# First cross attention: k and v projected ahead of the transposed P, and the sums of k at the head of VectorE's step

**Profiler page.** One profiled execution on the slowest core, in us unless ns is written; L12 is line 12 of the kernel. 1 busy time (PEld: TensorE's weight loads), 2 busy tenths in 40 slices (PEclk: granted clock), 3 DMA queues, 4 the chain that ended last, 5 costly groups with the idle time before them and its releaser, 6 DMA issues.

```text
span 1677.1 us, 38887 instructions
## 1 busy us (share of the span) xinstructions
PE 1495.3 (89%) x12442; PEld 1233.7 (74%) x12443; DVE 1259.7 (75%) x3064; ACT 1114.2 (66%) x2630; POOL 891.3 (53%) x789
## 2 busy tenths in 40 slices
PE   4888888888879997999995999999888999999888
PEld 3777777677767876777774888888676788888766
DVE  6888888888846557788884888888665677777766
ACT  4887777677735556777783777777532777777632
POOL 4667777677723104444423777777401777777500
PEclk9999999999979998899997999999999999999999
DMA  9700000000012322000000000000000000000000
GB/s 380 300 2 9 11 10 11 7 17 11 13 36 79 88 69 81 17 16 19 16 11 8 13 16 13 15 13 15 7 10 4 8 17 13 16 13 15 9 18 38
DMA packets 75548, 61.25 MB, mean 37 GB/s; under 512 B 40256, under 2 KB 61120, under 8 KB 74688
## 3 DMA queue, kind: packets, MB, share of 16 engines
q1 hardware_dynamic: 71360, 51.69, 9.5%
q0 software_dynamic: 4096, 8.40, 1.7%
HBM read 21.30 MB, written 30.41 MB: 31 GB/s over the span
## 4 chain that ended last, share of the span: by engine, by line
DVE 42%; PE 25%; ACT 18%; issue 9%; POOL 3%; DVEq 1%; DMA 1%; SPq 0%; ACTq 0%; POOLq 0%
ACT d_p L708 10%; DVE slot L1717 5%; DVE d_ss L1700 5%; DVE d_B L1708 4%; DVE d_A L1706 4%; PE slot L459 4%; ACT d_sq L1637 4%; PE slot L460 3%; PE slot L461 3%; PE slot L547 3%; PE slot L1836 3%; PE slot L1137 2%; DVE c_nm L1379 2%; DVE a_mx L728 2%; PE slot L623 2%
## 5 line engine op out<-in xcount | busy, mean ns | idle before, releaser
L1754 POOL TENSOR_TENSOR d_r<-d_vv,nhalf 128x16 f32<-128x16 f32 x64 | 186.1, 2908 | 211.4 <-DVE d_vv L1705 211.4
L993 POOL TENSOR_TENSOR rs<-mv,nhalf 128x1 f32 (+1 forms) x160 | 94.6, 591 | 267.8 <-DVE mv L988 198.7
L708 ACT ACTIVATE d_p<-slot,d_nm,d_r 128x128 f32<-128x128 f32 x512 | 185.9, 468 | 51.7 <-DVE d_nm L1721 51.7
L708 ACT ACTIVATE a_p<-slot,a_nm,a_rq 128x77 f32<-128x77 f32 x512 | 164.0, 429 | 36.5 <-DVE a_nm L732 36.5
L1700 DVE TENSOR_REDUCE d_ss<-d_sq 128x16 f32<-128x1024 f32 x64 | 78.1, 1220 | 98.8 <-ACT d_sq L1637 98.8
L1756 POOL TENSOR_TENSOR d_A<-d_A,d_B 128x1024 f32<-128x1024 f32 x64 | 151.3, 2364 | 0.0
L708 ACT ACTIVATE c_p<-slot,c_nm 128x77 f32<-128x77 f32 x512 | 117.9, 362 | 14.9 <-DVE c_nm L1379 14.7
L1621 PE MATMUL slot<-d_v,d_pT 128*128 128x65 f32 x1024 | 121.4, 272 | 0.0
L1621 PEld LDWEIGHTS slot<-d_v,d_pT 128*128 128x128 f32 x1024 | 119.6, 192 | 0.0
L1347 ACT ACTIVATE c_pT<-slot 77x1024 f32<-77x1024 f32 x64 | 67.7, 1058 | 44.8 <-PE slot L1271 44.7
L1048 POOL TENSOR_TENSOR a_rq<-a_vvq,nhalf 128x16 f32<-128x16 f32 x32 | 93.4, 2918 | 0.0
(11 more groups left out here) (283 smaller groups left out, 4569.9 us busy)
## 6 DMA issues: line engine op xcount, KB each, us to landing
routed<-zero SPq DMA_DIRECT2D x2, 9216.0 KB, 48.5
b_x<-routed SPq DMA_DIRECT2D x80, 64.0 KB, 1.8
answers<-b_y SPq DMA_DIRECT2D x40, 128.0 KB
X<-in_x SPq DMA_DIRECT2D x2, 1024.0 KB, 7.5
d_zx<-Z SPq DMA_DIRECT2D x64, 32.0 KB
H<-Z SPq DMA_DIRECT2D x64, 32.0 KB
out<-f_o SPq DMA_DIRECT2D x8, 256.0 KB, 2.0
d_zx<-Z SPq DMA_DIRECT2D x64, 31.8 KB
```

The costliest lines, as they stand in the source:

```text
L708: i = e.activation(t["p"][:, h, :], R[slot][:, k // nbank, nk * (k % nbank):nk * (k % nbank) + nk], ACT.Exp, bias=t["nm"][:, h:h + 1], sca ...
L993: return e.tensor_tensor(rs[:, bass.ds(b, 1)], mv[:, bass.ds(b, 1), 1:2].rearrange("p a b -> p (a b)"), nhalf[:, 0:1], ALU.pow)
L1754: e.tensor_tensor(t["r"][:, p, :], t["vv"][:, p, :], nhalf[:, 0:16], ALU.pow).then_inc(S("d_key"), 1)
```

**Old kernel.**

| what | value |
|---|---|
| median of 3 runs | 1672.63 us |
| the profiled execution's own time | 1678.92 us |
| its span | 1677.1 us |
| busy, whole span: PE, DVE, ACT, POOL | 89%, 75%, 66%, 53% |
| busy from 60 to 430 us (370 us of the first layer): PE | 322.02 us |
| the same: DVE | 323.46 us |
| the same: ACT | 284.23 us |
| the same: POOL | 258.33 us |
| q of the first and the last batch squared | 19.7 us, 441.7 us |

**Task.**

```python
def rmsnorm(x, w):
    var = jnp.mean(jnp.square(x), axis=-1, keepdims=True)
    return x * jax.lax.rsqrt(var + EPS) * w
# layer 1: H = 16 heads of q, HK = 4 of k and v, D = 64; inputs = context, latent = layernorm(x)
q = (latent @ wq.T).reshape(B, S_q, H, D)
k = (inputs @ wk.T).reshape(B, S_kv, HK, D)
v = (inputs @ wv.T).reshape(B, S_kv, HK, D)
q = rmsnorm(q, q_norm_w)
k = rmsnorm(k, k_norm_w)
...
scores = jnp.einsum('bkgqd,bksd->bkgqs', q, k)
attn = jax.nn.softmax(scores.astype(jnp.float32), axis=-1).astype(q.dtype)
out = jnp.einsum('bkgqs,bksd->bkgqd', attn, v)
...
x = x + out @ wo.T
# layer 2 begins: router on layernorm(x), 8 experts, the best 2 of each row
router_logits = x @ wg.T
topk_w, topk_idx = jax.lax.top_k(jax.nn.softmax(router_logits, axis=-1), 2)
```

**Change tried.** Three orders are changed; no operation is added or taken away. On TensorE, the projection of k and v of batch `it.b(1)` goes ahead of the transposes of P of batch `it.b(3)`, right behind the projection of q. On ScalarE, the copies of k and v go ahead of the copy of the first half of the transposed P. On VectorE, the sum of the squares of k, its scaling and the router's LayerNorm (`row_normed`) go ahead of the copy of the second half of the transposed P. GpSimd's order is as it was.

```diff
--- before.py
+++ after.py
@@ -532,6 +532,11 @@
                         mm = passes(e, R[0][:, h, :], [x[:, p, :] for x in a["xT"]],
                                     [w[:, 512 * h:512 * h + 512] for w in wq0])
                     mm.then_inc(S("a_pj"), 1)
+                    if it.seen(2):
+                        e.wait_ge(S("a_qTe"), it.upto(2))
+                    e.wait_ge(S("ac_cl"), count(b))
+                    passes(e, R[1][0:SK, 0, :], [c[:, it.m(1, 4), :] for c in a["c"]], [w[:] for w in wkv0])\
+                        .then_inc(S("a_pj"), 1)
                 b = it.b(3)
                 if b is not None:
                     for half, slot in ((0, 2), (1, 3)):
@@ -546,13 +551,6 @@
                             h = 8 * half + 4 * (c // 4) + 2 * (c % 2) + c // 2 % 2
                             mm = e.transpose(R[slot][0:SK, c // 4, 128 * (c % 4):128 * (c % 4) + 128], a["p"][:, h, :], ident[:])
                         mm.then_inc(S(("ac_PTa", "ac_PTb")[half]), 1)
-                b = it.b(1)
-                if b is not None:
-                    if it.seen(2):
-                        e.wait_ge(S("a_qTe"), it.upto(2))
-                    e.wait_ge(S("ac_cl"), count(b))
-                    passes(e, R[1][0:SK, 0, :], [c[:, it.m(1, 4), :] for c in a["c"]], [w[:] for w in wkv0])\
-                        .then_inc(S("a_pj"), 1)
                 b = it.b(2)
                 if b is not None:
                     e.wait_ge(S("a_qTe"), count(b))
@@ -661,11 +659,6 @@
                     if past(b - 1):
                         e.wait_ge(S("a_var"), count(b - 1, 3, 4))
                     e.activation(a["sq"][:].rearrange("p (a b) -> p a b", a=2), R[0][:], ACT.Square).then_inc(S("a_ev"), 1)
-                b = it.b(3)
-                if b is not None:
-                    e.wait_ge(S("ac_PTa"), count(b))
-                    e.activation(a["pT"][0:SK, 0:8, :].rearrange("p (a c) t -> p a (c t)", a=2), R[2][0:SK, :, :], ACT.Copy)\
-                        .then_inc(S("ac_pTa"), 1)
                 b = it.b(1)
                 if b is not None:
                     e.wait_ge(S("a_pj"), count(b, 2, 3))
@@ -673,6 +666,13 @@
                         e.wait_ge(S("a_k"), count(b - 1, 3, 3))
                     e.activation(a["kr"][0:SK, :], R[1][0:SK, 0, 0:256], ACT.Copy).then_inc(S("a_ev"), 1)
                     e.activation(a["v"][0:SK, it.m(1, 4), :], R[1][0:SK, 0, 256:512], ACT.Copy).then_inc(S("ac_v"), 1)
+                b = it.b(3)
+                if b is not None:
+                    e.wait_ge(S("ac_PTa"), count(b))
+                    e.activation(a["pT"][0:SK, 0:8, :].rearrange("p (a c) t -> p a (c t)", a=2), R[2][0:SK, :, :], ACT.Copy)\
+                        .then_inc(S("ac_pTa"), 1)
+                b = it.b(1)
+                if b is not None:
                     if past(b - 1):
                         e.wait_ge(S("a_qT"), count(b - 1))
                     e.activation(a["q"][:].rearrange("p (a b) -> p a b", a=2), R[0][:], ACT.Copy).then_inc(S("a_ev"), 1)
@@ -864,16 +864,6 @@
                 b = it.b(0)
                 if b is not None:
                     layernorm(e, X, a["xn"], b, it.m(0, 2)).then_inc(S("ac_xn"), 1)
-                b = it.b(3)
-                if b is not None:
-                    e.wait_ge(S("ac_PTb"), count(b))
-                    e.tensor_copy(a["pT"][0:SK, 8:16, :].rearrange("p (a c) t -> p a (c t)", a=2), R[3][0:SK, :, :])\
-                        .then_inc(S("ac_pTb"), 1)
-                row_normed(it)
-                b = it.b(2)
-                if b is not None:
-                    largest(b, it, 0, 2)
-                row_turned(it)
                 b = it.b(1)
                 if b is not None:
                     e.wait_ge(S("a_k"), count(b, 1, 3))
@@ -882,6 +872,18 @@
                     e.wait_ge(S("a_var"), count(b, 1, 4))
                     e.tensor_scalar(a["vvk"][0:SK, :], a["ssk"][0:SK, :], 1.0 / DH0, RMS_EPS, ALU.mult, ALU.add)\
                         .then_inc(S("a_var"), 1)
+                row_normed(it)
+                b = it.b(3)
+                if b is not None:
+                    e.wait_ge(S("ac_PTb"), count(b))
+                    e.tensor_copy(a["pT"][0:SK, 8:16, :].rearrange("p (a c) t -> p a (c t)", a=2), R[3][0:SK, :, :])\
+                        .then_inc(S("ac_pTb"), 1)
+                b = it.b(2)
+                if b is not None:
+                    largest(b, it, 0, 2)
+                row_turned(it)
+                b = it.b(1)
+                if b is not None:
                     e.wait_ge(S("a_ev"), count(b, 1, 3))
                     e.tensor_reduce(a["ssq"][:], a["sq"][:].rearrange("p (h d) -> p h d", d=DH0), AX.X, ALU.add)\
                         .then_inc(S("a_var"), 1)
```

More of the change, by code:

```diff
@@ L663, in body @@
                     e.activation(a["sq"][:].rearrange("p (a b) -> p a b", a=2), R[0][:], ACT.Square).then_inc(S("a_ev"), 1)
+                b = it.b(1)
+                if b is not None:
+                    e.wait_ge(S("a_pj"), count(b, 2, 3))
+                    if past(b - 1):
+                        e.wait_ge(S("a_k"), count(b - 1, 3, 3))
+                    e.activation(a["kr"][0:SK, :], R[1][0:SK, 0, 0:256], ACT.Copy).then_inc(S("a_ev"), 1)
+                    e.activation(a["v"][0:SK, it.m(1, 4), :], R[1][0:SK, 0, 256:512], ACT.Copy).then_inc(S("ac_v"), 1)
                 b = it.b(3)
@@ L670, in body @@
                 if b is not None:
[L671 to L675, removed]
                     if past(b - 1):
```

**After the run.** Slower: a run takes 1.4% more time than it did.

The changed kernel took 1696.74 us, the median of 6 runs (1692.35 to 1699.72), against 1673.02 us for the kernel before (6 runs, 1672.25 to 1675.63). The ratio is 1.0136, 95% interval 1.012 to 1.0151: about 24 us slower. The profiled execution of the changed kernel took 1702.43 us and that of the kernel before 1678.92, each some 6 us above its median, so the two traces differ by about as much as the medians do.

A forecast was written before the change was run, and what follows sets the result against it. It took VectorE to bound the first stage's 32 steps of about 13 us. A net loss of 0.9 us over about 29 steps, plus 26 us on 1672.6, gave 1698 us, range 1678 to 1711.

The forecast's parts named there:

- The wait at the head: Head of VectorE's step: the sum of k waits 1.92 us for GpSimd's square, in place of 0.81 before.
- The earlier copy of k: ScalarE copies k some 0.9 us sooner, but GpSimd reaches its square only after the split of the context.
- a net 0.9 us in each of 29 steps: First stage: VectorE's order slides by 1.1 us, less perhaps 0.2 to 0.4 given back; plus 26 us in all.
- Nothing later in the step has idle time to give this back: Behind VectorE's head wait, P's copy and the maxima that release the exponentials slide by 1.1 us, with no slack.
- What was given back: Perhaps 0.2 to 0.4 us: the router's LayerNorm less hindered by GpSimd, the first maxima no longer waiting for TensorE.
- The strongest way to be wrong: GpSimd's root and split don't hold the square; head wait vanishes, 0.8 us over 29 steps, 1650 us; faster 0.12.

**Why the prediction was right, and where it was off.**

The prediction was 1698 us, slower, from a range of 1678 to 1711; 1696.74 was measured. The main cause is the one it named, though two of its terms were off and one was missing. **The sum of the squares of k was put at the head of VectorE's step, where GpSimd has not yet made the squares.** With only that sum and its scaling put back behind the first maxima, and all else as changed, the kernel took 1679.6 us, ratio 1.003 in place of 1.0136 (the kernel before, timed with it, took 1675.1). With the sum left at the head and GpSimd's square moved ahead of its split of the context it took 1679.2 us, ratio 1.0024. Either way more than three quarters of the loss is gone, and at the upper ends of the two intervals (1.0058 and 1.0042) still more than half.

- **The wait at the head.** The prediction built it from GpSimd's order: variance root, split of the context, then the square, so 1.92 us of wait where 0.81 had been. The trace shows 1.81, released by the square, while ScalarE's copy of k was ready 0.8 us before the square began. Moving the square up cut the wait to 1.09 us. Right, and its reason shown.
- **The earlier copy of k.** The prediction held that it would come 0.9 us sooner, and that the square would not follow it, because of GpSimd's order. Both are in the trace, and the first was larger: counted from the start of VectorE's LayerNorm the copy began at 0.33 us where it had been 1.85, so 1.5 us sooner. Since GpSimd holds the square, the rest of it gained nothing. With VectorE's reordering and without that of TensorE and ScalarE the wait was 2.84 us in the step that was read and the kernel took 1767.0 us, so the earlier projection helps, but less than VectorE's new order needs.
- **What the reordering on TensorE and ScalarE costs.** It was not priced on its own. After the result I expected it to cost some 17 us; with VectorE's whole order put back the kernel took 1678.9 us, ratio 1.0025 (0.9999 to 1.005), so about 4 us, and by the interval anything from nothing to 8. VectorE then waits 1.42 us for the transposed P, but its instructions that GpSimd used to hold up run unhindered.
- **The term that was mis-sized: a net 0.9 us in each of 29 steps.** The product, 26 us, was near the 25.4 us of the trace, but its make-up was not so. Only the nine plain steps, with no more than the router's row of an older batch besides the layer's own work, lost 0.7 to 0.9 us, and three early ones 1.3. Even in the plain steps two terms were off and cancelled: VectorE's recorded idle time grew from 1.0 to 2.5 us in the mean, so by 1.5 where 1.1 was forecast, and 0.7 was given back where 0.2 to 0.4 was allowed for. Of the nine undisturbed steps that also do the work of a group of four rows the first two lost 0.5 and 0.2 and the other seven gained 0.05 to 0.4, because still more was given back. In their place came five steps in which TensorE's matmuls ran in part at its lower clock, 13.1 us of the profiled execution, which the prediction did not have at all. That the total came out so near is luck: the errors offset each other.
- **"Nothing later in the step has idle time to give this back."** Nearly so, but it is not only a slide: ScalarE's exponentials start from the delayed maxima, and the second sums then wait 0.54 us for them in a plain step (10.4 us in 21 steps). The prediction had that chain sliding along and no wait on it.
- **What was given back, and how.** Up to the end of the layer VectorE was busy 22.3 us less for the same instructions, 376.66 to 354.37. The router's LayerNorms were 5.3 us shorter in all, and the products of 128x8 between the maxima and the exponentials as much. In the kernel before, the building of the router's one-hot choices (`r_oh`) took 1,000 ns in the median, and the products with them 188 in the median and up to 1,041. In the changed kernel they take 225 in the median and at most 192. The trace before shows GpSimd's `a_kn`, the scaling of k, running from 279.10 to 280.14 us and `r_oh` from 279.21 to 280.22:

```profile
279.10 1.04 POOL L1035 TENSOR_TENSOR a_kn<-a_kr,a_rk 77x512 f32<-77x512 f32 x1
279.21 1.01 DVE L744 TENSOR_TENSOR r_oh<-r_id,expert 128x64 f32<-128x64 f32 x1
```

  In the same step of the changed kernel `a_kn` is over at 301.61 us and `r_oh` begins at 302.19. The Trainium skill, page "SBUF — State Buffer", section "SBUF: two separate sides", says that a VectorE operation with two SBUF inputs and a GpSimd operation that reads SBUF take a shared pair of ports in turn, each for its whole length. The trace agrees: `r_oh` ended 0.08 us after `a_kn`.
- **The strongest way to be wrong**, that GpSimd's root and split come early enough, did not happen: the root is released by VectorE's own statistics, so it moves with them.

How much of the loss in the median run is the wait itself and how much the lower clock that follows from it stays open. In the profiled execution the five slowed steps hold about half. Four of them can be put beside a step of the same kind that kept the clock: they were 1.3, 2.2, 2.0 and 2.3 us longer, so an estimate for the lower clock there is 8 us. For the fifth, at the start of the layer, there is no such step; it took 17.5 us. With six extra matmuls per step on TensorE, meant to keep the clock up, it took 16.1, its matmuls at full speed, against 12.7 in the kernel before. That kernel's matmuls kept their speed in four of the five steps, but some of its plain steps were 0.2 to 0.3 us longer, and it took 1703.6 us. The split matters little for the cause: with the wait cut to 1.09 us, four of the five slow steps were gone too, all but the one at the start of the layer.

**What to carry to other kernels.**

Filling an engine's wait with other work helps only if that work's own inputs are ready sooner than what the engine waited for; follow them through every engine that makes them, in that engine's order. When the work moved is fed by a slower engine, reorder the feeder as well: here one exchange on GpSimd took back most of the loss. And price a delay on a software pipeline twice, for the step itself and for what its longer idle stretches do to TensorE's clock.

**What the runs showed of the hardware that was not expected.**

- Waiting can cost more than its own length. With VectorE's order changed alone, VectorE waited 2.1 to 3.4 us in nearly every step; TensorE then stood idle 2.2 to 2.6 us ahead of the second scores, its mean granted clock in the four windows from 60 to 430 us was 0.78 to 0.87, and the products with v took some 3.6 us instead of 1.95 in most steps. In six steps with an idle stretch as long (2.45 to 2.48 us) they kept 1.95. With twelve matmuls per step added whose result nobody reads, the clock was 0.98 to 1.00 and the kernel 41 us faster. The Trainium skill, page "TensorE: Matmul & The Clock Gate", section "What's actually happening", says that the slow level is the default and that activity releases it. These runs agree.
- A longer wait can be nearly free. With the reordering on TensorE and ScalarE alone VectorE's wait grew from 0.81 to 1.42 us and the plain step from 13.06 to 13.12, since the shift took two of VectorE's operations out of the time of GpSimd's: 0.77 to 0.33 us for one LayerNorm, 0.52 to 0.17 for a product of 128x8. The LayerNorm reads one tensor of 128x128 from SBUF and the product two of 128x8, so both kinds were held up.
- A group of matmuls slowed by the clock keeps TensorE "busy": it was busy 10.00 of 10.00 us from 240 to 250 us of the changed kernel, at a clock of 0.66. The busy share alone would have named it the engine that sets the pace.
